# Two layers of attention and feed-forward on one core: the second attention's first scores and maxima issued inside the experts' last three steps

## What was changed

The generators of the second attention are started earlier and handed to the experts' programs. In the last group of experts, which is taken out of the loop, TensorE issues eight scores before the output of each of the last three steps, and VectorE takes three reductions and one split after its reads of three steps. The two PSUM tiles of scores change places, the first batch's turned maxima go to a bank of `ps_e`, the split of the queries stands one step earlier in every group, and ScalarE loads the exponential's table before its first step of the second attention.

```diff
         def _(dve):
             first.vector(dve)
-            mixed_rest, final_rest = mixed.vector(dve), final.vector(dve)
-            attention0.vector(dve, mixed_rest)
+            final_rest = final.vector(dve)
+            ahead = attention1.vector(dve, final_rest)
+            mixed_rest = mixed.vector(dve, ahead)
+            for _ in attention0.vector(dve, mixed_rest):
+                pass
             next(mixed_rest)
-            attention1.vector(dve, final_rest)
+            for _ in ahead:
+                pass
             next(final_rest)
...
         if layer == 1:
-            ps_s.append(psum("ps_s1_", [P, 2, W], F32))
+            ps_s.insert(0, psum("ps_s1_", [P, 2, W], F32))
+        def turned_maxima(b):
+            return ps_e[:, 1, 0:P // 2].bitcast(BF16) if layer == 1 and b == 0 else ps_n
...
                 pe.wait_ge(c["b_read"], NG)
+                pe.wait_ge(c["causal_in"], 16 * 4)
+                scores(0, 0)
+                scores(0, 1)
+                yield
                 pe.wait_ge(queries.copied, 2 * last)
-                pe.wait_ge(c["causal_in"], 16 * 4)
-            for b in STEPS:
+                scores(0, 2)
+                scores(0, 3)
+                yield
+                scores(1, 0)
+                scores(1, 1)
+                pe.wait_ge(c["h_ready"], NG * E * M)
+                turn_maxima(0)
+                yield
+                scores(1, 2)
+                scores(1, 3)
+                scores(2, 0)
+                scores(2, 1)
+                shifted_scores(0, 0)
+                shifted_scores(0, 1)
+                pe.wait_ge(c["y_read"], NG * E * G)
+                turn_maxima(1)
+                scores(2, 2)
+                scores(2, 3)
+                shifted_scores(0, 2)
+                shifted_scores(0, 3)
+            for b in STEPS if layer == 0 else range(1, B + 2):
...
         def on_vector(dve, beside):
             if layer == 0:
                 dve.wait_ge(cleared, 4)
-            else:
-                dve.wait_ge(c["y_read"], NG * E * G)
...
-            for b in STEPS:
+            if layer == 1:
+                maxima(0, 0)
+                yield
+                maxima(0, 1)
+                split(0)
+                yield
+                maxima(1, 0)
+                yield
+                maxima(1, 1)
+                split(1)
+                dve.wait_ge(c["y_read"], NG * E * G)
+                piece(-1, 1)
+            for b in STEPS if layer == 0 else range(0, B + 2):
...
+            else:
+                act.activation(c["warm_exp"][:], c["ones"][:, 0:1], ACT.Exp)
             for b in STEPS:
...
-                        if e == E - 2:
+                        if e == E - 3:
                             queries.split(dve, g - 1)
+                    if isinstance(g, int) and g == NG - 1 and E - 4 <= e < E - 1:
+                        next(ahead)
...
-            with dve.Fori(1, NG) as g:
+            with dve.Fori(1, NG - 1) as g:
                 group(g)
-            yield
+            group(NG - 1)
+            yield
...
+                    if isinstance(g, int) and g == NG - 1 and E - 3 <= e:
+                        next(ahead)
                     out(g, e)
...
-            with pe.Fori(1, NG) as g:
+            with pe.Fori(1, NG - 1) as g:
                 group(g)
+            group(NG - 1)
             yield
```

More of the change, by code:

```diff
@@ L507, in main_kernel @@
             "fma_ready": ctx.enter_context(nc.semaphore("fma_ready")),
-            "warm_silu": sb("warm_silu", [P, 1], F32),
+            "warm_silu": sb("warm_silu", [P, 1], F32), "warm_exp": sb("warm_exp", [P, 1], F32),
             "expert_in": [ctx.enter_context(nc.semaphore(f"expert_in{n}")) for n in range(2)],
@@ L589, in _ @@
             first.tensor(pe)
-            mixed_rest, final_rest = mixed.tensor(pe), final.tensor(pe)
-            attention0.tensor(pe, mixed_rest)
+            final_rest = final.tensor(pe)
+            ahead = attention1.tensor(pe, final_rest)
+            mixed_rest = mixed.tensor(pe, ahead)
+            for _ in attention0.tensor(pe, mixed_rest):
+                pass
             next(mixed_rest)
-            attention1.tensor(pe, final_rest)
+            for _ in ahead:
+                pass
             next(final_rest)
@@ L1047, in turn_maxima @@
                 wait(pe, ot_ready, b - 2)
-                pe.transpose(ps_n, upper_halves(b % 2, 0, P), identb[:]).then_inc(negt_done, 1)
+                pe.transpose(turned_maxima(b), upper_halves(b % 2, 0, P), identb[:]).then_inc(negt_done, 1)
             def output_read(b):
@@ L1099, in on_tensor @@
                 if b == -1:
-                    if layer == 1:
-                        pe.wait_ge(c["y_read"], NG * E * G)
                     turn_maxima(0)
-                if layer == 1 and b == 0:
-                    pe.wait_ge(c["h_ready"], NG * E * M)
                 if exists(b):
@@ L1231, in copy_maxima @@
                     wait(act, neg_laid[(b - 2) % SLOTS], laid(b - 2))
-                act.activation(neg_t[:, b % 2, :], ps_n[0:PARTS * H, :], ACT.Copy).then_inc(negt_ready, 1)
+                act.activation(neg_t[:, b % 2, :], turned_maxima(b)[0:PARTS * H, :], ACT.Copy).then_inc(negt_ready, 1)
             def copy_output(b):
@@ L1431, in on_gpsimd, with on_vector @@
             yield
-        def on_vector(dve):
+        def on_vector(dve, ahead):
             for b in range(B - 2, B + 2):
@@ L1548, in on_vector, with on_tensor @@
             qs.step(dve.tensor_scalar(c["ffn_wq"][:], wtmp, -MAGIC, None, ALU.add))
-            with dve.Fori(1, NG) as g:
+            with dve.Fori(1, NG - 1) as g:
                 group(g)
+            group(NG - 1)
             yield
-        def on_tensor(pe):
+        def on_tensor(pe, ahead):
             for b in range(B - 2, B + 2):
```

## The program it belongs to

```python
# x, ctx: (16, 128, 128); 16 heads of 8
x = x + cross_attention0(layernorm(x), ctx, ctx)
x = x + experts(layernorm(x))          # 8 experts of 128 -> 256 -> 128, top 2 of 8, exact GELU
x = x + cross_attention1(layernorm(x), ctx, ctx)     # key mask and causal mask
x = x + ternary_ffn(layernorm(x))      # SiLU gate, 128 -> 512 -> 128, quantised

def cross_attention1(query, key, value):
    Q, K, V = heads(query @ Wq), heads(key @ Wk), heads(value @ Wv)
    scores = einsum('bhqd,bhkd->bhqk', Q, K) / sqrt(8)
    scores = where(masked or causal, -inf, scores)
    return merge(einsum('bhqk,bhkd->bhqd', softmax(scores), V)) @ Wo

def experts(x):
    t = rms_norm(x) * w
    for e in range(8):                 # every token through every expert, weight c[:, e]
        out += c[:, e] * (gelu(t @ W1[e].T + b1[e]) @ W2[e].T + b2[e])
```

## The kernel as it stood

| what | value |
|---|---|
| median of three runs | 392.57 us |
| the profiled execution's own time | 393.34 us |
| span of its trace | 391.6 us |
| mean granted TensorE clock | 0.924 |
| TensorE matmul busy | 328.6 us (84%) |
| VectorE busy | 263.7 us (67%) |
| ScalarE busy | 217.9 us (56%) |
| GpSimd busy | 129.5 us (33%) |
| chain that ended last, by engine | TensorE 60%, VectorE 24%, ScalarE 5%, issue 4%, DMA 4% |

### One profiled run, no edit

One profiled execution on the slowest core, in us unless ns is written; L12 is line 12 of the kernel. 1 busy time (PEld: TensorE's weight loads), 2 busy tenths in 40 slices (PEclk: granted clock), 3 DMA queues, 4 the chain that ended last, 5 costly groups with the idle time before them and its releaser, 6 DMA issues.

```text
span 391.6 us, 9443 instructions
## 1 busy us (share of the span) xinstructions
PE 328.6 (84%) x3290; PEld 243.0 (62%) x3290; DVE 263.7 (67%) x725; ACT 217.9 (56%) x440; POOL 129.5 (33%) x211
## 2 busy tenths in 40 slices
PE   2475699999979999999999999958989887746855
PEld 0343578787743677667777767746777676523533
DVE  6776679898736644663534444297799999567894
ACT  2234367777845755434343345315867677946883
POOL 7526352252560101110010110107567576421341
PEclk9989589999978999999999999976999999966895
DMA  6658875554187603630153010024445440000011
GB/s 195 163 164 189 203 214 154 159 151 128 24 227 128 141 2 67 142 62 2 26 156 106 0 40 0 0 42 116 139 133 162 125 141 6 1 2 7 27 34 42
DMA packets 60283, 37.37 MB, mean 95 GB/s; under 512 B 46780, under 2 KB 54740, under 8 KB 60244
## 3 DMA queue, kind: packets, MB, share of 16 engines
q1 hardware_dynamic: 51732, 34.15, 33.4%
q10 hardware_dynamic: 8512, 2.71, 2.9%
HBM read 24.60 MB, written 9.44 MB: 87 GB/s over the span
## 4 chain that ended last, share of the span: by engine, by line
PE 60%; DVE 24%; ACT 5%; issue 4%; DMA 4%; ACTq 1%; SPq 1%; DVEq 0%
PE ps_h L1594 15%; PE ps_ym L1604 15%; DVE negs L1148 9%; PE ps_vn L1038 5%; PE ps_s L1002 5%; PE ps_e L1020 4%; DMA x_all<-in_x 3%; PE ps_oy L1073 2%; DVE negs L1156 2%; PE ps_oy L1063 2%; PE ps_tf L1996 1%; DVE gu L1857 1%; DVE negs L1159 1%; PE ps_b L1621 1%; DMA q_rows<-q_dram 1%
## 5 line engine op out<-in xcount | busy, mean ns | idle before, releaser
L1148 DVE TENSOR_REDUCE negs<-ps_s 128x8 f32<-128x1024 f32 x64 | 77.5, 1218 | 9.6 <-PE ps_s L1002 9.0
L1507 DVE SCALAR_TENSOR_TENSOR x_all<-ps_ym,c_g,x_all 128x128 f32 (+1 forms) x128 | 36.0, 344 | 63.2 <-PE ps_ym L1604 63.0
L1220 ACT ACTIVATE probs<-ps_e 128x512 f32<-128x512 f32 x128 | 69.7, 595 | 11.8 <-PE ps_e L1020 10.4
L1604 PEld LDWEIGHTS ps_ym<-w,hid 128*128 128x128 f32 x512 | 60.8, 192 | 9.2 <-issue 6.7
L1720 ACT ACTIVATE hid<-ps_h,b 128x512 f32<-128x512 f32 x64 | 43.2, 684 | 35.9 <-PE ps_h L1594 34.4
L1594 PE MATMUL ps_h<-tok_t,w 128*128 (+1 forms) x128 | 62.5, 612 | 0.0
L1604 PE MATMUL ps_ym<-w,hid 128*128 128x128 f32 x512 | 62.2, 276 | 0.0
L1002 PE MATMUL ps_s<-k_rows,q_rows 72*128 72x128 bf16 (+1 forms) x512 | 42.3, 230 | 5.9 <-DVE negs L1148 3.2
L1020 PE MATMUL ps_e<-q_rows,k_rows 76*128 76x128 bf16 x512 | 45.0, 228 | 0.4
L1020 PEld LDWEIGHTS ps_e<-q_rows,k_rows 76*128 76x128 bf16 x512 | 36.0, 102 | 5.1 <-issue 2.2
L1002 PEld LDWEIGHTS ps_s<-k_rows,q_rows 72*128 72x128 bf16 (+1 forms) x512 | 33.7, 103 | 8.2 <-issue 6.8
(11 more groups left out here) (218 smaller groups left out, 543.3 us busy)
## 6 DMA issues: line engine op xcount, KB each, us to landing
k_rows<-k_dram SPq DMA_DIRECT2D x32, 288.0 KB
q_rows<-q_dram SPq DMA_DIRECT2D x32, 288.0 KB
k_dram<-parts SPq DMA_DIRECT2D x35, 128.0 KB, 2.6
q_dram<-parts SPq DMA_DIRECT2D x18, 128.0 KB, 2.2
w<-in_w SPq DMA_DIRECT2D x16, 128.0 KB, 2.7
ctx_t<-in_ctx_t SPq DMA_DIRECT2D x4, 256.0 KB, 7.1
out<-x_all SPq DMA_DIRECT2D x16, 64.0 KB, 1.5
x_all<-in_x ACTq DMA_DIRECT2D x1, 768.0 KB, 10.8
```

The lines of the kernel that those rows point to most:

```text
L1148: dve.tensor_reduce(negs[:, b % 2, pair * PAIR:(pair + 1) * PAIR], ps_s[pair][:].rearrange("p n (h k) -> p (n h) k", h=HQ), AX_X, ALU.max, ...
L1220: act.activation(probs[:, s, q, :], ps_e[:, q % 2, :], ACT.Exp, scale=SCALE).then_inc(exp_done, 1)
L1507: dve.scalar_tensor_tensor(out=batch_of(x_all, g * G + j), in0=ps_y[:, e % 2, j * D:(j + 1) * D], scalar=c_g[:, j, e:e + 1], in1=batch_of( ...
L1604: last = pe.matmul(ps_y[:, e % 2, j * D:(j + 1) * D], hid[:, (e % 2) * M + m, j * P:(j + 1) * P], w2[:, e, m, :], start=(m == 0), stop=(m ...
```

## Measured

New time over old: 0.9897, so faster.

| | before | after |
|---|---|---|
| median, us | 393.44 (8 runs, 391.06 to 395.32) | 390.18 (8 runs, 386.92 to 392.01) |
| ratio of after to before | | 0.9897, 95% interval 0.9866 to 0.9928 |
| the profiled execution's own time and span, us | 393.34, 391.6 | 392.01, 390.3 |
| mean granted TensorE clock | 0.924 | 0.924 |

What follows compares the result with a forecast made beforehand. TensorE was taken to bound the experts' last steps, then VectorE's chain of score maxima the second attention's start. Removing 4.1 us of that chain, less 1.0 us of later reads, gives 3.1 us: 389.4 us, range 387.4 to 391.4.

Steps and rivals of the forecast that it cites:

- The sum: Experts' end into second attention: 4.1 us off VectorE's chain, last reads ending 1.0 us later, net 3.1 us gained.
- The price: Experts' last steps: three blocks of eight score matmuls, 0.45 us each, and a transpose add 1.4 us on TensorE.
- What the early split of the queries gives back: VectorE's last reads no longer stand behind that split, so of 1.4 us added they end only 1.0 us later.
- the whole chain from the first reduction to the third batch's transpose: Start of the second attention: this stretch, 257.35 to 268.82 us, was said to run on VectorE.
- The table load beside the chain: ScalarE's load of the exponential's table, 1.28 us, was said to lie beside VectorE's chain and pay little.
- The lead that should carry to the end: After 268.82 us work and order stay the same, so the net 3.1 us should last to the end.
- The clock: TensorE's granted clock around the second attention's start could move the forecast by 1 to 2 us either way.
- the slow stretch: 262 to 270 us, TensorE waiting for VectorE at clock 0.68; expected to stay, perhaps shortened.
- The way to a slower time: Third expert step from the end: full VectorE reads late, TensorE stalls, clock falls, 394.5 us; slower by over 1%: 0.04.
- The size: Whole kernel: 389.4 us, range 387.4 to 391.4; faster by over 1%: 0.32, within 1%: 0.64.

## Review

### Why the prediction was right, and where its terms were off

**The main cause.** The kernel became 1.0% faster (390.18 us, ratio 0.9897, interval 0.9866 to 0.9928) because three of the four reductions that TensorE had to wait for, with one split, moved into time in which VectorE idled beside the experts. With only that hand-over taken out, and the peeled last group, the exchanged PSUM tiles, the early split of the queries and the early table load all kept, the kernel took 392.74 us, ratio 0.9992 (0.9957 to 1.0027): no gain clear of the noise was left. The hand-over is worth the difference between the two, 2.56 us by the medians (392.74 against 390.18) and 2.51 us in the traces, at the transpose of the third batch's maxima, where the chain goes back to TensorE. What was kept is worth at most 1.7 us by that interval, and 0.2 us in the trace near the end of the second attention.

**The sum.** The forecast took 4.1 us of VectorE's chain away, added 1.4 us of TensorE work in the experts, gave 0.4 us of it back because the split of the queries no longer stands ahead of the last reads, and came to 3.1 us. Counted from the start of the last group of experts, the one reduction left began at 34.04 us in place of 37.11: 3.07 us. That the total fits so well is in part luck, as two misses cancel. The price was a little undersized: the experts' last output ended 1.57 us later, not 1.41, as the outputs behind a block of scores took 1.84 to 1.85 us in place of 1.78. What the early split of the queries gives back was undersized as well: 0.56 us, not 0.4; with the hand-over taken out the first reduction too began 0.56 us earlier than before the change. That TensorE pays in full there holds: it was busy 32.87 of the group's 32.88 us, and with each score block computed twice the last output ended 1.34 us later, three times 0.45.

The forecast took the whole chain from the first reduction to the third batch's transpose for VectorE's. Part of it was TensorE's, at half clock (0.85 to 0.87 us for eight score matmuls that take 0.45 at full clock): 1.1 us in the part that was removed (260.27 to 261.40 us in the trace before) and 2.9 us behind it (263.13 to 265.99). The chain before:

```profile
263.13 0.29 PE ps_vn L1048
263.42 0.85 PE ps_s L1002 x8
264.27 0.85 PE ps_e L1020 x8
265.12 0.87 PE ps_s L1002 x8
...
266.01 1.23 DVE negs L1148
```

The sum did not suffer, as it removed the stretch as it stood.

**The table load beside the chain.** Right: with the load back in front of the first exponential the kernel took 389.88 us, and the transpose of the third batch's maxima stayed at 40.74 us against 40.75.

**The lead that should carry to the end.** It did in sum, but not as a constant, and this step was too simple. First it grew by 0.7 us, to 3.75 at that transpose. The hand-over is not the cause: with it taken out the way from the first reduction to the transpose was 0.68 us shorter too (10.79 in place of 11.47 us). Before the change the two small operations in which VectorE splits batch 2's maxima each ran into one of GpSimd's, the normalisation of the queries (L274) and the first causal mask (L1300); the timeline before:

```profile
267.10 1.04 POOL L274 TENSOR_TENSOR q_xn<-q_xn,q_rstd 128x512 f32<-128x512 f32 x1
268.09 1.23 POOL L1300 TENSOR_SCALAR_AFFINE_SELECT probs<-probs 128x512 f32<-128x512 f32 x2
```

```profile
267.27 0.90 DVE L1156 TENSOR_TENSOR negs<-negs 128x16 f32<-128x16 f32 x1
268.20 0.56 DVE L1159 TENSOR_TENSOR negs<-negs 128x16 f32<-128x16 f32 x1
```

Undisturbed, each takes 0.17 us; the first ended 0.03 us after the normalisation (268.17 against 268.14), the second 0.03 us after the first of the two masks (268.76 against 268.73). After the change one of the two was caught (0.18 and 0.92 us). The Trainium skill, "SBUF — State Buffer", section "SBUF: two separate sides", says that a VectorE operation with two inputs in SBUF and a GpSimd operation that reads SBUF take a shared pair of ports as an exclusive lock, and that the loser fully blocks; the trace agrees, by those ends. That accounts for 0.36 us. Some 0.2 us more is batch 2's second reduction, which before had to wait for the scores at half clock shown above (the two reductions took 2.58 us, after the change 2.35).

Then the lead shrank. From the transpose to batch 1's values products the kernel needed 8.06 us in place of 7.17, since TensorE's clock was 0.50, its lower level of 1.2 GHz, for 4.70 us of unbroken work, where before it had been 0.74 and 0.78 in the two halves of that stretch. The lead was 2.86 us there and 2.69 near the end of the second attention (the load of the last stage's SiLU table). So the step came out near its forecast because a gain of 0.7 us and a loss of 0.9 us, neither foreseen in size, nearly cancel.

**The clock.** The forecast allowed 1 to 2 us either way and expected the slow stretch to stay, perhaps shortened. It stayed and was shorter, but it came at a worse place. Busy time by stretch before the change:

```profile
257.40:262.00 4.60, 1.73 (x17) 1.34 (x17) 4.36 (x6) 0.27 (x1) 0.00 (x0) 0.81 0.38 79
262.00:268.80 6.80, 4.09 (x34) 3.55 (x34) 6.38 (x18) 3.83 (x6) 3.76 (x5) 0.63 0.32 94
268.80:272.20 3.40, 3.38 (x58) 2.90 (x59) 2.57 (x4) 1.35 (x3) 2.75 (x5) 0.74 0.22 22
272.20:276.00 3.80, 3.80 (x49) 3.33 (x49) 1.67 (x4) 3.09 (x7) 1.18 (x3) 0.78 0.43 147
```

After the change the clock was 1.00 in the first 4.50 us behind the experts, then 0.80, 0.50 and 0.89 in stretches of 3.40, 4.70 and 3.30 us. With half clock and full clock as the only levels, that makes about 10.2 us at half clock before and 6.8 us after, up to batch 1's values products (an estimate from these rows: twice the share that is missing from full clock). But before, half of it lay between 262.0 and 268.8 us, where TensorE worked only 4.09 of 6.80 us and otherwise waited; after, 4.70 us of it lay on work without a pause, and the way over that work became 0.9 us longer. TensorE had worked 0.49 of the 3.40 us ahead. With ten matmuls of 512 columns put into that wait, the clock behind them was 1.00, the same work took 5.50 us, and the net position was 1.6 us better, in one trace each. The Trainium skill, "TensorE: Matmul & The Clock Gate", section "What's actually happening", says that the default state is throttled and that activity releases it; that agrees with these stretches, 0.50 behind 0.49 us of work in 3.40 and 1.00 behind 3.90 us of work in 3.90.

**The way to a slower time.** The step of the experts with the split of the queries, a reduction and the maxima's split was feared to fill VectorE and stall TensorE. It came close: 3.80 us of work in a step of 4.01, and VectorE still waited 0.20 us for TensorE. The clock inside the experts stayed at 1.00.

**The size.** 390.18 us lies inside 387.4 to 391.4; by the ratio the kernel is 1.03% faster, where 0.8% was forecast. The forecast gave 0.64 to a change within 1% and 0.32 to one faster by over 1%; the interval, 0.7 to 1.3%, holds both. The 3.1 us had been taken from a median of three runs before, 392.57; eight runs put it at 393.44. The traces show 2.7 us up to near the end of the second attention, just below the 2.8 to 5.3 us of the ratio's interval; the medians differ by 3.26 us. The 0.9 us that the last stage took less in the trace after (51.21 in place of 52.12 us from the SiLU table to the end) are not put down to the change: with the hand-over taken out that stage took 51.13.

**What stays open.** How much of the lost 0.9 us could be won in the whole time: the run with the ten matmuls took 389.28 us from four runs, too few to tell it from 390.18.

### What to carry to other kernels

When a stage begins with a chain on an engine that idled in the stage before, its first pieces can move ahead, and the gain is the chain's pieces minus what they add on the engine that sets the pace there: here 4.1 us less 1.57 us, which is the 2.5 us that the time lost again without the hand-over. Count the rest of that chain too, because the wait that stays decides the clock at which the busy engine resumes. Peeling the loop and exchanging the banks were only means, and moving the table load changed nothing that shows; the experiment that keeps them all and takes out the hand-over is the one that shows what paid.

### What the runs showed of the hardware that was not expected

TensorE was granted half clock through 4.70 us in which it worked without a pause, after a stretch of 3.40 us with 0.49 us of work; in the run with the table load at its old place the same work ran at 0.57 and took 7.30 us to batch 1's values products in place of 8.06, with the same instructions. There TensorE had worked 1.52 us in the 3.40 us ahead, as the load held back the first exponentials and so a part of its work. So the clock alone moves such a stretch by most of a microsecond; whether the work ahead or chance made this difference is not shown.

The third store of the last queries, 128 KB, let the DMA queue go on 2.37 us after its issue in the trace after the change, 2.39 to 2.65 us in three others, and 3.47 and 3.68 us in the last two (score blocks computed twice, and ten matmuls in TensorE's wait). In both of these the long one cost the chain 1.2 us, as the queue lays the next batch's maxima and loads its rows behind it. A lead won earlier can be lost at such a place.
